# A transformer layer on eight cores: the first stage in a fixed order of arrival

**Trace summary.** How to read it: one execution, slowest core, us unless ns; L and a number is a source line. 1 busy time by engine, 2 the same in 40 slices (tenths; PEclk the granted TensorE clock), 3 DMA queues, 4 the chain that set the end, 5 groups by cost and what they waited for, 6 DMA issues and landing times.

```text
span 2076.9 us, 27856 instructions; the slowest of 8 cores (2066.7 to 2076.9 us)
## 1 busy us (share of the span) xinstructions
PE 2032.5 (98%) x10480; PEld 1009.0 (49%) x10480; DVE 1084.9 (52%) x1361; ACT 439.2 (21%) x672; POOL 216.3 (10%) x412
## 2 busy tenths in 40 slices
PE   3999999999999998999999999999999999999999
PEld 1555565656656553444444444444444444444444
DVE  4532656656665646777777777777777301010101
ACT  2331333333333320122222212222222000000000
POOL 1000000000000020111121111112111100000000
PEclk9999999999999999999999999999999999999999
DMA  9513676686686688668865555555655767475651
GB/s 224 163 46 68 104 125 107 102 130 99 103 130 100 117 145 170 125 125 153 162 130 93 89 82 90 93 82 85 94 86 83 170 123 153 80 144 90 145 88 61
DMA packets 244963, 236.81 MB, mean 114 GB/s; under 512 B 176608, under 2 KB 176736, under 8 KB 241760
## 3 DMA queue, kind: packets, MB, share of 16 engines
q0 software_dynamic: 58752, 142.63, 43.6%
q1 hardware_dynamic: 186080, 92.40, 19.0%
HBM read 306.28 MB, written 20.97 MB: 158 GB/s over the span
## 4 chain that ended last, share of the span: by engine, by line
PE 95%; DMA 3%; DVE 1%; issue 0%; POOL 0%; SPq 0%; DVEq 0%; POOLq 0%
PE psA L576 20%; PE psA L614 11%; PE psW L411 11%; PE psB L576 10%; PE psW L423 5%; PE psW L614 5%; PE psB L614 5%; PE psW L401 5%; PE psW L576 5%; PE psA L373 3%; PE psW L462 3%; PE psA L444 2%; DMA xt<-xkv 2%; PE psB L373 2%; PE psA L541 1%; PE psW L541 1%
## 5 line engine op out<-in xcount | busy, mean ns | idle before, releaser
L576 PE MATMUL psA<-h,s 128*128 128x512 bf16 x992 | 234.3, 379 | 0.0
L411 PE MATMUL psW<-h,wk 128*128 128x512 bf16 x1024 | 230.3, 379 | 0.0
L576 PE MATMUL psA<-h,a 128*128 128x512 bf16 x992 | 224.4, 379 | 1.1 <-DVE h L872 0.8
L576 PE MATMUL psB<-t,a 128*128 128x512 bf16 x992 | 224.2, 379 | 0.0
L887 DVE TENSOR_TENSOR osb<-psA,x2r 128x512 f32<-128x512 f32 x16 | 11.1, 692 | 397.3 <-PE psA L614 397.3
L614 PE MATMUL psA<-wd,hidden 128*128 128x512 bf16 x768 | 192.5, 379 | 0.0
L411 PEld LDWEIGHTS psW<-h,wk 128*128 128x128 bf16 x1024 | 100.2, 98 | 117.4
L576 PEld LDWEIGHTS psA<-h,a 128*128 128x128 bf16 x992 | 96.9, 98 | 118.6 <-issue 2.1
L947 ACT ACTIVATE p<-psA,stats 128x1280 bf16<-128x1280 f32 (+1 forms) x64 | 105.4, 1648 | 229.4 <-DVE stats L708 229.4
L576 PEld LDWEIGHTS psA<-h,s 128*128 128x128 bf16 x992 | 97.1, 98 | 117.0
L576 PEld LDWEIGHTS psB<-t,a 128*128 128x128 bf16 x992 | 97.1, 98 | 117.0
(11 more groups left out here) (129 smaller groups left out, 2381.7 us busy)
## 6 DMA issues: line engine op xcount, KB each, us to landing
wd<-wd_t POOLq DMA_DIRECT2D x64, 512.0 KB, 5.3
a<-wg_t POOLq DMA_DIRECT2D x124, 256.0 KB, 6.5
a<-wu_t POOLq DMA_DIRECT2D x124, 256.0 KB, 6.6
xt<-xkv SPq DMA_DIRECT2D x16, 1024.0 KB, 7.1
wq<-wq_t POOLq DMA_DIRECT2D x16, 512.0 KB, 7.1
wk<-wk_t POOLq DMA_DIRECT2D x16, 512.0 KB, 7.9
xr<-xkv POOLq DMA_DIRECT2D x16, 512.0 KB, 7.3
x2r<-x2s SPq DMA_DIRECT2D x32, 256.0 KB, 6.8
```

Source lines behind the costliest of these rows:

```text
L411: mm = pe.matmul(bank(k, b), sb["wk"][:, cc, :], h1[:, cc, c * 512:(c + 1) * 512], start=(cc == 0), stop=(cc == NKT - 1))
L576: mm = pe.matmul(bank(k, b), left[:, c, :], right[:, c, :], start=(c == 0), stop=(c == 7))
```

**Old kernel.**

| | before |
|---|---|
| time, median of 3 runs | 2082.01 us (2079.45 to 2134.6) |
| time of the profiled execution | 2078.51 us |
| span of its slowest core | 2076.9 us (cores from 2066.7) |
| TensorE busy | 2032.5 us, 98% |
| VectorE, ScalarE, GpSimd busy | 52%, 21%, 10% |
| TensorE busy in 0 to 60 us | 25.8 us |
| DMA engines busy in 10 to 60 us | 0.97 to 1.04 of 16 engines |
| first query projection starts | 165.05 us |

**Reference program.**

```python
def layernorm(x):                      # no scale, no shift
    return (x - mean(x)) / sqrt(var(x) + 1e-5)

# x: 4 x 2048 x 2048, 16 heads of 128, hidden size 8192
h = layernorm(x)
q, k, v = heads(h @ wq.T), heads(h @ wk.T), heads(h @ wv.T)
x = x + merge(softmax(causal(q @ k.T / sqrt(128))) @ v) @ wo.T
h = layernorm(x)
x = x + (silu(h @ w_gate.T) * (h @ w_up.T)) @ w_down.T
```

**Patch.** The first stage gets a fixed order of arrival. SyncE issues x tile 0; GpSimd issues the first 256 columns of `wva0` (two blocks), x tiles 1 and 2, and the other 256 columns (two blocks). SyncE issues x tile 3 and those after it only once the first block of the second 256 columns has landed. There are five x buffers in place of three, and the normalised tiles lie elsewhere. The values of tiles 0 to 2 are computed in two passes of 256 columns; from tile 3 on, step n computes tile (n-1) of half 0. Half 1 is computed for all 16 tiles after the last of half 0. `wva1`, and `wq` and `wk` behind it on the same queue, are loaded after the normalisation of tile 10. The transposes use four PSUM banks (4 to 7) in place of two, and the values banks 0 to 3. VectorE normalises tiles 0 to 2 right after their own statistics, and a ScalarE activation on a constant goes ahead of the first one that needs data. The mask is loaded behind the x tiles.

```diff
@@ -56,8 +56,10 @@
     "xt0":    (X0 + 32768, [128, D], F32),
     "xt1":    (X0 + 40960, [128, D], F32),
     "xt2":    (X0 + 49152, [128, D], F32),
-    "htm0":   (X0 + 57344, [128, D], BF16),
-    "htm1":   (X0 + 61440, [128, D], BF16),
+    "xt3":    (X0 + 57344, [128, D], F32),
+    "xt4":    (V0 + 57344, [128, D], F32),
+    "htm0":   (V0 + 49152, [128, D], BF16),
+    "htm1":   (V0 + 53248, [128, D], BF16),
 
     "wv0":    (X0, [128, NKT, 256], BF16),
     "wv1":    (X0 + 8192, [128, NKT, 256], BF16),
@@ -212,7 +214,8 @@
     k.xkv = nc.dram_tensor("xkv", [S, D], F32, kind="ExternalInput")
     k.wq = nc.dram_tensor("wq_t", [NH, 128, NKT, 128], F32, kind="ExternalInput")
     k.wk = nc.dram_tensor("wk_t", [NH, 128, NKT, 128], F32, kind="ExternalInput")
-    k.wva = nc.dram_tensor("wva_t", [2, 4, 128, 4, 512], F32, kind="ExternalInput")
+    k.wva = nc.dram_tensor("wva_t", [2, 2, 128, 8, 256], F32, kind="ExternalInput")
+    k.wvm = nc.dram_tensor("wvm_t", [4, 128, 4, 512], F32, kind="ExternalInput")
     k.wvp = nc.dram_tensor("wvp_t", [4, 128, NKT, 256], F32, kind="ExternalInput")
     k.woa = nc.dram_tensor("woa_t", [NH, 128, 1024], F32, kind="ExternalInput")
     k.wob = nc.dram_tensor("wob_t", [NH, 128, 1024], F32, kind="ExternalInput")
@@ -349,41 +354,58 @@
     h1 = sb["h1"]
     v = sb["v"]
 
-    def turn(n, groups):
-        for g in groups:
+    def turn(n):
+        for g in range(4):
             at = 4 * n + g
             if g == 0:
                 pe.wait_ge(k.v_norm, n + 1)
-            if at >= 2:
-                pe.wait_ge(k.a_t, at - 1)
+            if at >= 4:
+                pe.wait_ge(k.a_t, at - 3)
             for i in range(4):
                 c = 4 * g + i
-                mm = pe.matmul(bank(k, 6 + g % 2, i * 128, (i + 1) * 128),
+                mm = pe.matmul(bank(k, 4 + g, i * 128, (i + 1) * 128),
                                sb["htm%d" % (n % 2)][:, c * 128:(c + 1) * 128], eye[:, :],
                                start=True, stop=True)
             mm.then_inc(k.p_t, 1)
 
+    def v_pair(t, p):
+
+        if p == 0:
+            pe.wait_ge(k.a_t, 4 * t + 4)
+        for c in range(NKT):
+            if t == 0 and c % 8 == 0:
+                pe.wait_ge(k.d_wva[2 * p + c // 8], 16)
+            mm = pe.matmul(bank(k, t, 256 * p, 256 * p + 256), h1[:, c, t * 128:(t + 1) * 128],
+                           sb["wva0"][:, c, 256 * p:256 * p + 256], start=(c == 0), stop=(c == NKT - 1))
+        if p == 1:
+            mm.then_inc(k.p_va[0], 1)
+
     def v_tile(t, g):
         pe.wait_ge(k.a_t, 4 * t + 4)
-        if t >= 3:
-            pe.wait_ge(k.a_va if g == 0 else k.v_va, t - 2)
+        if t >= 4:
+            pe.wait_ge(k.a_va if g == 0 else k.v_va, t - 3)
+        elif g == 1:
+            pe.wait_ge(k.a_va, 13 + t)
         for c in range(NKT):
-            if t == 0 and c % 4 == 0:
-                pe.wait_ge(k.d_wva[4 * g + c // 4], 16)
-            mm = pe.matmul(bank(k, 3 * g + t % 3), h1[:, c, t * 128:(t + 1) * 128],
+            if g == 1 and t == 0 and c % 4 == 0:
+                pe.wait_ge(k.d_wva[4 + c // 4], 16)
+            mm = pe.matmul(bank(k, t % 4), h1[:, c, t * 128:(t + 1) * 128],
                            sb["wva%d" % g][:, c, :], start=(c == 0), stop=(c == NKT - 1))
         mm.then_inc(k.p_va[g], 1)
 
     pe.wait_ge(k.d_eye, 16)
-    for n in range(NKT):
-        turn(n, (0, 1))
-        if n >= 1:
-            v_tile(n - 1, 0)
-        turn(n, (2, 3))
-        if n >= 4:
-            v_tile(n - 4, 1)
+    for n in range(3):
+        turn(n)
+        v_pair(n, 0)
+    v_pair(0, 1)
+    v_pair(1, 1)
+    turn(3)
+    v_pair(2, 1)
+    for n in range(4, NKT):
+        turn(n)
+        v_tile(n - 1, 0)
     v_tile(15, 0)
-    for t in range(12, 16):
+    for t in range(NKT):
         v_tile(t, 1)
 
     def work_bank(n):
@@ -662,32 +684,36 @@
         dve.bn_aggr(col(C_MV + 2 * (n % 2), 2), col(C_ST + 24 * (n % 2), 24)).then_inc(k.v_st, 1)
 
     def stats(n):
-        dve.wait_ge(k.d_x[n % 3], 16 * (n // 3 + 1))
+        if n in (1, 2):
+            dve.wait_ge(k.d_xs[n - 1], 16)
+        else:
+            dve.wait_ge(k.d_x[n % 5], 16 * (n // 5 + (0 if n % 5 in (1, 2) else 1)))
         for q in range(4):
             dve.bn_stats(col(C_ST + 24 * (n % 2) + 6 * q, 6),
-                         sb["xt%d" % (n % 3)][:, q * 512:(q + 1) * 512]).then_inc(k.v_st, 1)
+                         sb["xt%d" % (n % 5)][:, q * 512:(q + 1) * 512]).then_inc(k.v_st, 1)
         aggregate(n)
 
     def norm(n):
         dve.wait_ge(k.a_rs, n + 1)
         if n >= 2:
             dve.wait_ge(k.p_t, 4 * (n - 1))
-        dve.tensor_scalar(sb["htm%d" % (n % 2)][:, :], sb["xt%d" % (n % 3)][:, :],
+        dve.tensor_scalar(sb["htm%d" % (n % 2)][:, :], sb["xt%d" % (n % 5)][:, :],
                           col(C_MV + 2 * (n % 2)), col(C_RS + n % 2),
                           AOP.subtract, AOP.mult).then_inc(k.v_norm, 1)
 
     def v_tile_copy(t):
         dve.wait_ge(k.p_va[1], t + 1)
-        dve.tensor_copy(sb["v"][:, 4:8, t * 128:(t + 1) * 128], bank(k, 3 + t % 3)).then_inc(k.v_va, 1)
-
-    for n in range(NKT):
+        dve.tensor_copy(sb["v"][:, 4:8, t * 128:(t + 1) * 128], bank(k, t % 4)).then_inc(k.v_va, 1)
+
+    for n in range(3):
         stats(n)
-        if n >= 1:
-            norm(n - 1)
-        if n >= 6:
-            v_tile_copy(n - 6)
-    norm(15)
-    for t in range(10, 16):
+        norm(n)
+    stats(3)
+    for n in range(3, NKT):
+        if n + 1 < NKT:
+            stats(n + 1)
+        norm(n)
+    for t in range(NKT):
         v_tile_copy(t)
 
     def k_copy(h, c):
@@ -904,22 +930,27 @@
     def turn_copies(n):
         for g in range(4):
             act.wait_ge(k.p_t, 4 * n + g + 1)
-            act.copy(sb["h1"][:, 4 * g:4 * g + 4, n * 128:(n + 1) * 128], bank(k, 6 + g % 2)).then_inc(k.a_t, 1)
+            act.copy(sb["h1"][:, 4 * g:4 * g + 4, n * 128:(n + 1) * 128], bank(k, 4 + g)).then_inc(k.a_t, 1)
 
     def v_tile_copy(t):
         act.wait_ge(k.p_va[0], t + 1)
-        act.copy(sb["v"][:, 0:4, t * 128:(t + 1) * 128], bank(k, t % 3)).then_inc(k.a_va, 1)
+        act.copy(sb["v"][:, 0:4, t * 128:(t + 1) * 128], bank(k, t % 4)).then_inc(k.a_va, 1)
 
     act.wait_ge(k.v_eps, 1)
-    for n in range(NKT):
+    act.activation(col(C_WARM), col(C_EPS), AF.Ln).then_inc(k.a_warm, 1)
+    for n in range(3):
         deviation(n)
-        if n >= 1:
-            turn_copies(n - 1)
-        if n >= 3:
-            v_tile_copy(n - 3)
-    turn_copies(15)
-    for t in range(13, 16):
-        v_tile_copy(t)
+        turn_copies(n)
+    deviation(3)
+    for n in range(3, NKT):
+        if n + 1 < NKT:
+            deviation(n + 1)
+        turn_copies(n)
+        if n == 3:
+            v_tile_copy(0)
+        v_tile_copy(n - 2)
+    v_tile_copy(14)
+    v_tile_copy(15)
 
     def q_copy(h, c):
         n = n_q(h, c)
@@ -1004,15 +1035,16 @@
 
 def sp_program(sp, k):
     sb = k.sb
-    for n in range(NKT):
-        if n >= 3:
-            sp.wait_ge(k.v_norm, n - 2)
-        sp.dma_start(out=sb["xt%d" % (n % 3)][:, :],
-                     in_=k.xkv[n * 128:(n + 1) * 128, :]).then_inc(k.d_x[n % 3], 16)
+    for n in [0] + list(range(3, NKT)):
+        if n == 3:
+            sp.wait_ge(k.d_wva[2], 16)
+        if n >= 5:
+            sp.wait_ge(k.v_norm, n - 4)
+        sp.dma_start(out=sb["xt%d" % (n % 5)][:, :],
+                     in_=k.xkv[n * 128:(n + 1) * 128, :]).then_inc(k.d_x[n % 5], 16)
         if n == 0:
             sp.dma_start(out=sb["eye"][:, :], in_=k.eye[:, :]).then_inc(k.d_eye, 16)
-        if n == 2:
-            sp.dma_start(out=sb["mask"][:, :], in_=k.msk[:, :]).then_inc(k.d_msk, 16)
+    sp.dma_start(out=sb["mask"][:, :], in_=k.msk[:, :]).then_inc(k.d_msk, 16)
 
     for h in range(NH):
         for i in range(8):
@@ -1074,10 +1106,20 @@
     def chunk_done(n):
         pool.wait_ge(k.p_w[n % 2], n // 2 + 1)
 
-    for g in range(2):
-        for cc in range(4):
-            pool.dma_start(out=sb["wva%d" % g][:, 4 * cc:4 * cc + 4, :],
-                           in_=k.wva[g, cc, :, :, :]).then_inc(k.d_wva[4 * g + cc], 16)
+
+    def wva_load(p):
+        for cc in range(2):
+            pool.dma_start(out=sb["wva0"][:, 8 * cc:8 * cc + 8, 256 * p:256 * p + 256],
+                           in_=k.wva[p, cc, :, :, :]).then_inc(k.d_wva[2 * p + cc], 16)
+
+    wva_load(0)
+    for n in (1, 2):
+        pool.dma_start(out=sb["xt%d" % n][:, :], in_=k.xkv[n * 128:(n + 1) * 128, :]).then_inc(k.d_xs[n - 1], 16)
+    wva_load(1)
+    pool.wait_ge(k.v_norm, 11)
+    for cc in range(4):
+        pool.dma_start(out=sb["wva1"][:, 4 * cc:4 * cc + 4, :],
+                       in_=k.wvm[cc, :, :, :]).then_inc(k.d_wva[4 + cc], 16)
     pool.dma_start(out=sb["wq"][:, :, :], in_=k.wq[0, :, :, :]).then_inc(k.d_wq, 16)
     pool.dma_start(out=sb["wk"][:, :, :], in_=k.wk[0, :, :, :]).then_inc(k.d_wk, 16)
     pool.wait_ge(k.p_va[0], 16)
```

(12 more changed lines are left out.)

**Predicted.** First stage bound by transfers until about 65 us, then TensorE: transposes of tile 3 near 36 plus 113.5 us end it at 149.5 instead of 165.05, 15.5 us earlier. Predicted 2066 us, range 2056 to 2076.

**After the run.** Change in run time: -0.35%.

The changed kernel takes 2075.14 us in the median of twelve runs, the kernel before 2082.09 us in its twelve on the same chip. The ratio of their times is 0.9965, with a 95% interval of 0.9955 to 0.9975: 7.3 us (5.2 to 9.4) less, about half of the 15.5 us that were forecast. (Executions in which a die ran at a lower clock are left out of the ratio; they are what the highest time, 2326.84 us, comes from.)

A forecast was written before the change was run, and what follows sets the result against it.

The forecast's parts named there:

- the 15.5 us that were forecast: First stage: it would end at about 149.5 us instead of 165.05, and what follows would shift whole.
- The slow matmul: First pass, TensorE fed tile by tile: 16 matmuls would stay at 5.79 us instead of 3.45; slower by over 2%: chance 0.02.
- the 37 us feared: First pass: cost of 16 x 2.3 us if matmuls stayed slow, against 15.5 gained, giving 2104 us.
- landing of tile 3 at 31: Early transfers: with seven blocks ahead and the hold, x tile 3 lands at about 31 us, an estimate.
- its transposes at 36: x tile 3 after landing: statistics 2.47 us, aggregate and normalisation about as much again, so transposes start near 36 us.
- 113.5 us of TensorE work: From tile 3's transposes: 13 tiles of transposes and values 56.6, one half tile 1.7, second pass of 16 tiles 55.2 us.
- the narrower pieces of 512 bytes: Early weight loads: narrower pieces, together with cold matmuls, may take a few us back from the gain.
- 4.35 us per tile: First pass on TensorE: transposes 0.9 us and value tile 3.45 us; arrivals at 3.5 us keep ahead of it.

**Why the direction was right and the size was not.**

**The main cause of the measured 7.3 us** is that the second value half, `wq` and `wk` are no longer transferred among the early x tiles. With these six blocks issued early again and all else as changed, the query projection started at 170.3 us in place of 156.6, and the kernel took 2086.05 us, slower than the kernel before. So the one wait that holds these loads back until tile 10 is normalised is worth 13.7 us of the stage, and the rest of the change, with the six blocks in the way, costs 6.0 us (170.3 to 164.3). Within it the hold of x tile 3 (SyncE issues it only when the third of the four weight blocks of the first value half has landed) earns its place: without it the query projection started at 161.0, and with tile 3 released one block earlier at 159.7, as TensorE then waited 8.9 and 6.1 us for value weights.

**Right steps.** The prediction said that the stage was bound by transfers at first, that the six blocks leave that part, and that what follows the stage shifts whole. The stage ended 7.7 us earlier in the median of the cores and the kernel became 7.3 us faster. The slow matmul did not last through the first pass: the value tiles behind the transposes of tile 4 took 3.62 us and the pace was 4.34 us per tile, so the 37 us feared were not paid. The measured 2075.1 us lies inside the stated range of 2056 to 2076, at its slow end.

**Where the other half went.** The prediction set three points on one line: landing of tile 3 at 31, its transposes at 36, and 113.5 us of TensorE work from there to 149.5. On the slowest core they came at 34.2, 41.6 and 157.07, so the three terms were short by 3.2, 2.4 and 1.9 us.

- *Landing, 3.2 us short.* The prediction priced a block at 3.5 us and put the landing at 31, an estimate; eight blocks (tile 3 and the seven ahead of it) are 28 us at that price, which leaves 3 us for the start and the hold. The price held on the average: two weight blocks at 135 GB/s written, 3.9 us each, two at 177, 3.0 each, and four x tiles at 312 GB/s, 3.4 each, are 27.1 us. The step that failed is the rest: the start and the hold took 7.1 us in place of 3. The core moved 0.36 MB in its first 4 us, and at the end of the hold 89 GB/s in 27 to 30 us; tile 3 took 7.7 us from its issue at 26.5 to its statistics. The prediction also feared the narrower pieces of 512 bytes. With the weights in whole pieces the query projection started 1.7 us earlier, but the hold ended no earlier (24.9 us in the median) than in another kernel with narrow pieces, so this share is not shown. The Trainium skill (DMA: Bandwidth & Descriptors, Specifications) puts the size from which a transfer runs at line rate at 512 bytes. The traces nearly agree: whole pieces of 4 KB raised the rate by 6%, from 135 to 143 GB/s, in 8 to 12 us, and hardly changed it, from 168 to 174, in 22 to 24.
- *VectorE, 2.4 + 1.9 us short.* The step that failed was "statistics take 2.47 us, aggregate and normalisation about as much again", which is the latency of one tile on a free VectorE, with TensorE free as well. TensorE was at three half tiles (passes of 256 value columns) until 40.05, 0.8 us longer than landing and 5 us allow, and then waited 1.6 us for VectorE. In the changed kernel VectorE has three statistics of 2.47, three aggregates of 0.26 and two normalisations of 1.35 to do between the landing of tile 3 and the transposes of tile 4: 10.9 us of the 11.8 that pass (34.21 to 46.05). The prediction checked its 4.35 us per tile against arrivals only, not against these. With half the columns of tiles 3 to 5 left out of the statistics the transposes of tile 4 came 2.7 and the query projection 2.6 us earlier, of which 0.6 was an earlier landing; counted from tile 3's statistics on each core, tile 4's transposes came 2.0 us earlier.
- *Tile 4, not tile 3.* The prediction counted from the transposes of tile 3. But TensorE had to wait again ahead of those of tile 4 (1.62 us), and only from there on was it without a gap. A kernel with whole pieces that also normalised tile 3 before the statistics of tile 4 brought tile 3's transposes 3.0 us forward in the median (41.2 to 38.2) and tile 4's 1.3 (45.7 to 44.5), and the query projection came no earlier (157.0). Counted from tile 3's statistics, tile 4's transposes came no earlier either (12.4 us after them, 12.2 in the changed kernel). What tile 4 had won went in the next tile: the wait ahead of its transposes was 2.7 to 4.8 us on the eight cores (3.28 in place of 1.62 on the slowest), the granted clock in 40 to 50 us was 0.66 to 0.83 of full, and the next tile took 5.8 to 7.3 us in place of 4.34. The Trainium skill (TensorE: Matmul & The Clock Gate, HAM oscillation — how this bites in real kernels) says that a wait for data can bring the clock back to its lower level of 1.2 GHz, at which the next matmuls then start; the trace of this kernel agrees, with 16 matmuls in 4.76 us behind the longer wait and 3.62 in the full clock of 2.4 GHz. The length of the wait alone does not settle it: one core of the changed kernel waited 3.19 us in the same place and kept the full clock, and one core with half the statistics lost it after 2.10.

What stays open: the earlier normalisation has a figure only on top of whole pieces, where it made the query projection 2.1 us later (154.9 to 157.0), and each of these starts is from one execution. Why the first two weight blocks ran at 135 GB/s and the next two at 177, and what decides whether a wait costs the clock, is not shown. The 6.0 us that the rest of the change costs with the early blocks was not divided among its parts.

**What to carry to other kernels.**

When loads are put in a fixed order, give the start and every hold a time of their own beside the price of the blocks (here 7.1 us beside 27.1), and then follow the first tiles through every engine in program order: the start of the gapless stretch is set by the last tile ahead of which the engine that bounds the rest (here TensorE) still waits, here tile 4, and by all that another engine must do for the tiles in front of it. Loads that are needed last should be issued last; here one wait ahead of six weight blocks made the difference between 6 us lost and 7.7 us gained in the stage. A step that is brought forward alone may only lengthen the next wait, and a longer wait of TensorE can cost its clock.

**What was not expected of the hardware.**

The same load ran at two speeds. A weight block that is cast from f32 to bf16, 512 KB written, took 3.9 us when it was the first in flight (135 GB/s) and 3.0 us some 15 us later (177), both times alone and in pieces of 512 bytes; 1 MB of x without a cast took 3.4 us (312 GB/s). Pieces eight times as long made the first stretch 6% faster (143 GB/s) and the later one hardly (174 GB/s for 168 in 22 to 24 us).

The clock of TensorE fell on all eight cores in the kernel whose wait ahead of tile 4's transposes had grown to 2.7 to 4.8 us: a kernel whose data came earlier ended the stage no earlier for it. Yet a wait of 3.19 us in the same place, on one core of the changed kernel, left the clock at its full level.
